# Transformer layer, one core: second turn of the maxima at tick 4, merged stack loads, first norm on GpSimd

### What does this kernel compute?

```python
def attn(x, Wqkv, Wo, bo):
    q, k, v = split_heads(x @ Wqkv)          # (B, 16, T, 16) each
    q, k = rope(q), rope(k)                  # pairs (2i, 2i+1) are rotated
    att = softmax(causal(q @ k.T * 16**-0.5))
    return merge_heads(att @ v) @ Wo + bo
def ffn(x):
    gf = global_net(x.mean(axis=1))          # three small layers
    out = x
    for _ in range(3):
        tf = sigmoid(gelu(gelu(gelu(out @ w1 + b1) @ w2 + b2) @ w3 + b3) @ w4 + b4)
        coupling = 0.1 + adaptive_range * (0.7*gf + 0.3*tf - 0.5) * 2
        out = out + coupling * twist(out)
    return out
x = x + attn(layernorm(x))
x = x + ffn(layernorm(x))
```

### Which lines change?

Group 1's turn goes from tick 7 to tick 4 (in the first frame it stays at 7), the third group's from 20 to 21, and the unit tables follow: group 1 is finished in tick 3 instead of tick 5. The q and k parts lie in DRAM by part, group, dimension and head, so that three loads, of K and Q each, take the place of six per group (Q is read as a broadcast of one part). The first norm's scaling goes from ACT to POOL. The eviction of heads into osb waits only for the store of the half that it overwrites. In the ffn, units move behind the second layer's matmul, ahead of the third layer's.

```diff
-Q_PARTS = [0, 0, 1, 1, 0, 2]
-K_PARTS = [0, 1, 0, 1, 2, 0]
+Q_PARTS = [0, 0, 0, 1, 1, 2]
+K_PARTS = [0, 1, 2, 0, 1, 0]
...
-         7: ("turn", NOW, 1), ... 16: ("v", NEXT, 3), ... 20: ("turn", NOW, 3), 21: ("y", PAST, 0), 22: ("y", PAST, 1), ...
+         4: ("turn", NOW, 1), ... 20: ("v", NEXT, 3), 21: ("turn", NOW, 3), 22: ("y", PAST, 0), 24: ("y", PAST, 1), ...
...
+BANK7_0 |= {7: ("turn", NOW, 1), 27: ("turn", NOW, 3), 34: ("xn", LATER, 0), 35: ("xn", LATER, 1),
...
-UNITS_F = {(1, 0): 3, (4, 0): 0, (1, 1): 1, (2, 0): 1, (3, 0): 2}
+UNITS_F = {(1, 0): 3, (4, 0): 0, (1, 1): 0, (2, 0): 3, (3, 0): 1}
...
-UNITS_L = [2, 3, 4, 6, 1, 4, 5, 1, 1, 6, 1, 6, 8, 0, 2, 2, 7, 6, 5, 2]
-UNITS_T = [7, 2, 3, 8, 0, 4, 0, 0, 9, 0, 1, 7, 1, 2, 4, 4, 8, 5, 5, 4]
+UNITS_L = [7, 1, 5, 4, 0, 5, 4, 2, 0, 8, 1, 4, 6, 2, 6, 2, 6, 5, 5, 1]
+UNITS_T = [8, 4, 4, 6, 0, 7, 0, 0, 7, 0, 1, 6, 1, 2, 3, 5, 6, 4, 4, 4]
...
+BANDS = [(0, 3), (3, 5), (5, 6)]
-OUT_STORE, RES_LOAD, BO = 27, 30, 32
+OUT_STORE, RES_LOAD, BO = 29, 32, 35
...
-        q_dram = nc.dram_tensor("q_parts_dram", (C, 3, T), BF16, kind="Internal").ap()
+        q_dram = nc.dram_tensor("q_parts_dram", (3, NG, D, HG, T), BF16, kind="Internal").ap()
...
-                for r in bands:
-                    for st, dram, part in ((KS, k_dram, K_PARTS[r]), (QS, q_dram, Q_PARTS[r])):
-                        src = dram[g * HG * D:(g + 1) * HG * D, part, :]
-                        sp.dma_start(st[D * r:D * (r + 1), g, :, :],
-                                     src.rearrange("(j d) t -> d j t", d=D)).then_inc(stk[g], 16)
+                first, last = bands
+                rows = slice(D * first, D * last)
+                sp.dma_start(KS[rows, g, :, :],
+                             k_dram[K_PARTS[first]:K_PARTS[last - 1] + 1, g]).then_inc(stk[g], 16)
+                sp.dma_start(QS[rows, g, :, :], q_dram[Q_PARTS[first], g].unsqueeze(0)
+                             .to_broadcast([last - first, D, HG, T])).then_inc(stk[g], 16)
...
+            def apply1(b, t):                                             # on POOL
+                pool.wait_ge(n1_rs, 2 * (b + 1))
+                g.tensor_scalar(xn[:, t], xn[:, t], mv[:, 0, t, 0:1], rstd[:, 0, t:t + 1],
+                                ALU.subtract, ALU.mult).then_inc(n1, 1)
...
-                if live(b + LATER) and APPLY <= t < APPLY + TB:           # on ACT
-                    apply(b + LATER + 1, 0, xn, t - APPLY, n1_rs, n1)
...
-                if c == 0:
-                    for m, (of, _) in enumerate(STORES.values()):
-                        if of == (g - 1) % NG and (g > 0 or live(b - 1)):
-                            act.wait_ge(o_st[m], 16 * (b + (g > 0)))
+                for m, (of, q) in enumerate(STORES.values()):
+                    if of == (g - 1) % NG and (g > 0 or live(b - 1)) and q.start <= c * CW < q.stop:
+                        act.wait_ge(o_st[m], 16 * (b + (g > 0)))
...
-                    v.stream_shuffle(swp[:], raw[:, (8 * b + u) % 3], [d ^ 1 for d in range(32)]).then_inc(v_ord, 1)
+                    v.stream_shuffle(swp[:], raw[:, (8 * b + u) % 3], [d ^ HG for d in range(32)]).then_inc(v_ord, 1)
...
-                    pe.wait_ge(stk[g], 16 * 2 * len(Q_PARTS) * (n // AB + 1))
+                    pe.wait_ge(stk[g], 16 * 2 * len(BANDS) * (n // AB + 1))
```

More of the change, by code:

```diff
@@ L57 @@
 PAST, NOW, NEXT, LATER = -1, 0, 1, 2
[L60 to L65, removed]
+BANK7 = {0: ("rope", NEXT, 0), 1: ("v", NEXT, 0), 3: ("rope", NEXT, 1), 4: ("turn", NOW, 1), 5: ("wo", PAST, 0),
+         6: ("rope", NEXT, 2), 8: ("wo", PAST, 1), 9: ("rope", NEXT, 3), 10: ("v", NEXT, 1), 11: ("wo", PAST, 2),
+         12: ("wo", PAST, 3), 13: ("v", NEXT, 2), 14: ("ln2", PAST, 0), 15: ("ln2", PAST, 1), 18: ("ln2", PAST, 2),
+         19: ("ln2", PAST, 3),
+         20: ("v", NEXT, 3), 21: ("turn", NOW, 3), 22: ("y", PAST, 0), 23: ("rope", NEXT, 4), 24: ("y", PAST, 1),
+         25: ("y", PAST, 2), 26: ("rope", NEXT, 5), 27: ("y", PAST, 3), 29: ("rope", NEXT, 6), 32: ("rope", NEXT, 7),
          34: ("turn", NEXT, 0), 35: ("xn", LATER, 0), 36: ("xn", LATER, 1), 37: ("xn", LATER, 2),
          38: ("xn", LATER, 3)}
-BANK7_0 = {t: use for t, use in BANK7.items() if t not in (20, 34, 35, 36)}
-BANK7_0 |= {27: ("turn", NOW, 3), 34: ("xn", LATER, 0), 35: ("xn", LATER, 1), 36: ("turn", NEXT, 0)}
+BANK7_0 = {t: use for t, use in BANK7.items() if t not in (4, 21, 34, 35, 36)}
+BANK7_0 |= {7: ("turn", NOW, 1), 27: ("turn", NOW, 3), 34: ("xn", LATER, 0), 35: ("xn", LATER, 1),
+            36: ("turn", NEXT, 0)}
 def live(b):
@@ L190, in sem @@
             return ctx.enter_context(nc.semaphore(name))
-        q_dram = nc.dram_tensor("q_parts_dram", (C, 3, T), BF16, kind="Internal").ap()
-        k_dram = nc.dram_tensor("k_parts_dram", (C, 3, T), BF16, kind="Internal").ap()
+        q_dram = nc.dram_tensor("q_parts_dram", (3, NG, D, HG, T), BF16, kind="Internal").ap()
+        k_dram = nc.dram_tensor("k_parts_dram", (3, NG, D, HG, T), BF16, kind="Internal").ap()
         o_dram = nc.dram_tensor("heads_dram", (H, 32, T), F32, kind="Internal").ap()
@@ L221, in program @@
         rstd = sb("rstd", [P, 2, TB])
-        shift_n = sb("shift_n", [P, 2, TB])
+        shift2 = sb("shift2", [P, TB])
         raw = sb("raw", [P, 3, CW])
@@ L368, in store_parts @@
                 sp.wait_ge(rp_p2, 8 * b + u + 1)
-                sp.dma_start(dram[tile * P:(tile + 1) * P, :, c * CW:(c + 1) * CW],
-                             parts[:, u % 2]).then_inc(p_st[u % 2], 16)
+                dst = dram[:, 2 * tile:2 * tile + 2, :, :, c * CW:(c + 1) * CW]
+                sp.dma_start(dst.rearrange("p g d j t -> (g d j) p t"), parts[:, u % 2]).then_inc(p_st[u % 2], 16)
             def load_stack(b, g, bands):
@@ L429, in tick @@
                     if first <= t < first + 3 and live(b + whose):
-                        load_stack(b + whose, g, (2 * (t - first), 2 * (t - first) + 1))
+                        load_stack(b + whose, g, BANDS[t - first])
                 if t == OUT_STORE and live(b + PAST):
@@ L463, in _, with root, std1, std2 @@
             pool.wait_ge(w_ld, 16 * 11)
-            def std(count, n, blocks, mv_ready, rs_ready):
-                pool.wait_ge(mv_ready, count + 1)
+            def root(n, blocks, rs_ready, done):
                 r = rstd[:, n, blocks]
                 g.tensor_scalar(r, mv[:, n, blocks, 1], EPS, None, ALU.add).then_inc(rs_ready, 1)
-                pool.wait_ge(rs_ready, 4 * count + 1)
+                pool.wait_ge(rs_ready, done + 1)
                 g.tensor_tensor(r, r, power[:, blocks], ALU.pow).then_inc(rs_ready, 1)
[L471 to L475, removed]
+            def std1(b):
+                pool.wait_ge(n1_mv, b + 1)
+                root(0, slice(0, TB), n1_rs, 2 * b)
+            def apply1(b, t):
+                pool.wait_ge(n1_rs, 2 * (b + 1))
+                g.tensor_scalar(xn[:, t], xn[:, t], mv[:, 0, t, 0:1], rstd[:, 0, t:t + 1],
+                                ALU.subtract, ALU.mult).then_inc(n1, 1)
+            def std2(b, c):
+                n, blocks = 2 * b + c, slice(4 * c, 4 * c + 4)
+                pool.wait_ge(n2_mv, n + 1)
+                root(1, blocks, n2_rs, 4 * n)
+                pool.wait_ge(n2_rs, 4 * n + 2)
+                g.tensor_tensor(shift2[:, blocks], mv[:, 1, blocks, 0], rstd[:, 1, blocks], ALU.mult)\
+                    .then_inc(n2_rs, 1)
+                pool.wait_ge(n2_rs, 4 * n + 3)
+                g.tensor_scalar(shift2[:, blocks], shift2[:, blocks], -1.0, None, ALU.mult).then_inc(n2_rs, 1)
             def rope(b, t):
@@ L522, in tick @@
                     causal(b, t)
-                if live(b) and BO <= t < BO + TB:
-                    n = t - BO
+                if live(b) and BO <= t < BO + TB // 2:
                     pool.wait_ge(r_ld, 16 * (b + 1))
-                    g.tensor_tensor(res[:, n], res[:, n], bo_s[:], ALU.add).then_inc(r_bo, 1)
+                    for n in (2 * (t - BO), 2 * (t - BO) + 1):
+                        g.tensor_tensor(res[:, n], res[:, n], bo_s[:], ALU.add).then_inc(r_bo, 1)
                 if live(b + PAST) and t in LN2_RSTD:
-                    c = LN2_RSTD[t]
-                    std(2 * (b + PAST) + c, 1, slice(4 * c, 4 * c + 4), n2_mv, n2_rs)
+                    std2(b + PAST, LN2_RSTD[t])
                 if live(b + LATER) and t == RSTD:
-                    std(b + LATER, 0, slice(0, TB), n1_mv, n1_rs)
+                    std1(b + LATER)
+                if live(b + LATER) and APPLY <= t < APPLY + TB:
+                    apply1(b + LATER, t - APPLY)
                 if live(b + NEXT):
@@ L591, in split @@
                     a.activation(parts[:, u % 2, 1], raw[:, (8 * b + u) % 3], ACT.Copy).then_inc(rp_p1, 1)
[L593 to L596, removed]
             def norms(b, t):
@@ L600, in norms @@
                     n, f = LN2_APPLY[t], b + PAST
+                    act.wait_ge(n2_rs, 4 * (2 * f + n // 4 + 1))
```

(15 more changed lines are left out.)

### Where does the old version spend its time?

One profiled execution on the slowest core, in us unless ns is written; L12 is line 12 of the kernel. 1 busy time (PEld: TensorE's weight loads), 2 busy tenths in 40 slices (PEclk: granted clock), 3 DMA queues, 4 the chain that ended last, 5 costly groups with the idle time before them and its releaser, 6 DMA issues.

```text
span 1861.9 us, 25697 instructions
## 1 busy us (share of the span) xinstructions
PE 1578.7 (85%) x8384; PEld 660.8 (35%) x8384; DVE 1238.7 (67%) x3476; ACT 1090.8 (59%) x2167; POOL 585.9 (31%) x878
## 2 busy tenths in 40 slices
PE   3479798898889988898888988898898998698866
PEld 1123233443334333443334333443334432243232
DVE  2388587668866787577876687667875678476123
ACT  2136476655856477565756467665766566465733
POOL 3534253401633035411543026420534026110300
PEclk9679899999999999999999999999999999899978
DMA  2716725342373235441373234650463223500300
GB/s 83 124 39 93 127 69 91 77 80 33 109 110 72 46 82 107 91 89 24 113 108 75 51 66 105 102 97 13 115 101 78 41 59 104 81 24 1 104 12 23
DMA packets 103030, 140.57 MB, mean 75 GB/s; under 512 B 14192, under 2 KB 66544, under 8 KB 102896
## 3 DMA queue, kind: packets, MB, share of 16 engines
q1 hardware_dynamic: 102896, 138.92, 37.8%
HBM read 87.23 MB, written 50.86 MB: 74 GB/s over the span
## 4 chain that ended last, share of the span: by engine, by line
PE 58%; DMA 11%; ACT 10%; DVE 9%; POOL 6%; issue 4%; SPq 2%; ACTq 0%; POOLq 0%; DVEq 0%
PE ps L848 56%; DMA heads_dram<-osb 4%; ACT prob L621 4%; DMA recip_dram<-den 4%; DVE ps L741 3%; DVE mx L745 2%; DMA xn<-in_x 2%; ACT prob L674 1%; POOL raw L486 1%; DMA QS<-shp 1%; POOL rot L494 1%; ACT osb L613 1%; PE ps L902 1%; POOL prob L514 1%; POOL res L526 1%
## 5 line engine op out<-in xcount | busy, mean ns | idle before, releaser
L621 ACT ACTIVATE prob<-ps 128x512 f32<-128x512 f32 (+1 forms) x1280 | 645.0, 560 | 201.1 <-PE ps L848 197.7
L741 DVE CUSTOM_DVE_ANT_0 ps<-ps,mask 128x128 f32<-128x128 f32 (+3 forms) x1024 | 481.8, 515 | 294.5 <-PE ps L848 293.0
L848 PE MATMUL ps<-KS,QS 96*128 96x512 bf16 (+3 forms) x1536 | 465.8, 340 | 65.4 <-DVE mx L741 20.8
L848 PE MATMUL ps<-QS,KS 99*128 99x512 bf16 (+3 forms) x1536 | 443.9, 340 | 82.8 <-ACT prob L621 43.0
L514 POOL TENSOR_SCALAR_AFFINE_SELECT prob<-prob 128x256 f32<-128x256 f32 (+1 forms) x384 | 190.6, 499 | 983.5 <-ACT prob L621 983.0
L745 DVE TENSOR_REDUCE mx<-ps 128x1 f32<-128x512 f32 x512 | 326.4, 684 | 90.9 <-PE ps L848 89.4
L848 PE MATMUL ps<-prob,V 128*32 128x512 f32 (+3 forms) x3072 | 327.5, 514 | 48.1 <-ACT osb L613 35.6
L848 PEld LDWEIGHTS ps<-KS,QS 96*128 96x128 bf16 x1536 | 141.3, 99 | 420.9 <-DVE mx L741 164.3
L848 PEld LDWEIGHTS ps<-QS,KS 99*128 99x128 bf16 x1536 | 142.8, 100 | 289.7 <-ACT prob L621 166.7
L848 PE MATMUL ps<-oT,w_s 128*128 128x512 f32 x384 | 188.5, 614 | 0.0
L848 PE MATMUL ps<-prob,w_s 64*128 64x256 f32 (+2 forms) x576 | 159.4, 478 | 25.1 <-ACT prob L674 24.2
(11 more groups left out here) (86 smaller groups left out, 1455.5 us busy)
## 6 DMA issues: line engine op xcount, KB each, us to landing
KS<-k_parts_dram SPq DMA_DIRECT2D x192, 128.0 KB, 7.2
QS<-q_parts_dram SPq DMA_DIRECT2D x192, 128.0 KB, 7.7
q_parts_dram<-parts SPq DMA_DIRECT2D x32, 384.0 KB, 3.3
k_parts_dram<-parts SPq DMA_DIRECT2D x32, 384.0 KB, 2.9
heads_dram<-osb SPq DMA_DIRECT2D x24, 512.0 KB, 3.8
xn<-in_x SPq DMA_DIRECT2D x8, 1024.0 KB, 8.3
res<-in_x SPq DMA_DIRECT2D x8, 1024.0 KB, 6.9
out_y<-res SPq DMA_DIRECT2D x8, 1024.0 KB, 8.3
```

The source lines that it names most:

```text
L621: a.activation(prob[:, buffer(b, step, pair), h % 2, 0:w], ps[:, s_bank(n), 0:w], ACT.Exp, scale=float(D) ** -0.5).then_inc(s_free, 1)
L741: v.tensor_tensor_reduce(out=bank, in0=bank, in1=mask[:, off:off + w], scale=1.0, scalar=NEG, op0=ALU.add, op1=ALU.max, accum_out=mx[:, g ...
L848: return t_.matmul(dst, lhsT, rhs, start=first, stop=last)
```

### How fast was the old version?

| | before |
|---|---|
| median of 3 runs | 1863.67 us |
| the profiled execution, its time | 1863.64 us |
| the profiled execution, its span | 1861.9 us |
| PE busy | 1578.7 us (85%) |
| DVE busy | 1238.7 us (67%) |
| ACT busy | 1090.8 us (59%) |
| POOL busy | 585.9 us (31%) |
| chain that ended last: PE / DMA / ACT / DVE | 58% / 11% / 10% / 9% |
| KS and QS stack loads | 192 + 192, 128 KB each, landing after 7.2 and 7.7 us |
| first norm, its 64 scalings on ACT (128x256) | 617 ns each, median |

### Faster or slower?

Run time went up by 11.3%.

The changed kernel takes 2074.66 us (median of four runs, 2066.12 to 2077.74) against 1862.98 us for the kernel before: 1.1128 times as long, with a 95% interval of 1.1089 to 1.1168. That is 212 us slower where 34 us faster was forecast.

A forecast was written before the change was run, and what follows sets the result against it. PE, busy 85% of the span, was taken to bound the kernel, so gains lay in its waits. The terms 24 + 8 + 5 + 4 + 2 - 9 = 34 us led to 1830 us, range 1806 to 1853.

The forecast's parts named there:

- should shrink with half as many DMAs to issue: In the ramp, PE's single 18.4 us wait for the first stack shrinks with half the DMAs: 5 us gained.
- The other side: Merged loads land much later than 7 us, group 2's first units wait some 6 us per batch: 1875 us; slower, chance 0.09.
- The turn at tick 4: At group 1's first score, SP stores the maxima before the reciprocals' wait; of PE's 32.6 us wait, 24 us goes.
- Eviction by half: At the eviction of osb, the wait behind the store of the last group's second half falls away: 8 us gained.
- Units ahead of layer 3: In the ffn, they cover part of PE's 24.2 us wait for the second layer's gelu: 4 us gained.
- The first norm on POOL: Frees ACT in eight ticks of each frame, about even in the ramp: 2 us gained.
- The new waits: Group 2's units, coming three ticks sooner, cause new waits: 9 us set against the gains.

### Why was the prediction wrong?

**The main cause.** The merging of the stack loads made the loss. Each load with three or two parts has the parts outermost and ran on three or two of the 16 DMA engines: in the ramp (the start of the run) the DMA share was 0.18 to 0.19 and then 0.14, at up to 79 and at 55 GB/s, against 1.09 and 125 GB/s before. The packet count fits: the 128 loads of three or two parts come with 1728 packets under 512 B fewer than the same loads with their rows turned, 13 or 14 fewer each. Transfers issued right behind such loads waited for them: in one middle frame the 8 KB store of the maxima took 25.11 us in the chain instead of 2.81, the store of heads 27.36 instead of 10.83. PE's waits for stacks and maxima rose by 195.8 us, beside a loss of 212 us. Turning the rows of the same six loads, dimension outermost, took the kernel from 2074.66 to 1850.67 us; the merged loads alone, put into the kernel before with the layout that they need, took it to 2082.20 us.

**The failed step: "should shrink with half as many DMAs to issue: 5 us".** That is what the merged loads were to save in the ramp. They were priced by their number, as if SP's issuing were the limit, and what they do to the other transfers of the queue was put at nothing. The ramp's wait for the stacks, 18.4 us before, became two waits of 42.7 us in all in the first 210 us, and over the whole span the waits for stacks and maxima grew by 195.8 us. Fewer loads did help once they were spread over 16 engines: with the rows turned, six loads per group left 40.1 us of waits for the stacks (17.3 in the ramp), where one load per part left 70.7 (21.5 in the ramp), in a kernel that was about 26 us slower. What had to be read was how a load is spread: the bytes per outermost entry, and how many entries there are.

**The other side was named, and undersized.** Merged loads that land late were the rival, at 6 us in each of seven batches, 1875 us in all. Its reason was three times the bytes in one DMA, and that was not it: with the rows turned the same 384 KB landed after 5.8 us (K) and 7.6 us (Q). And it took the loads to delay only the units that read them. In the changed kernel PE waited 13.1 to 19.8 us for a stack in each of the seven later frames, and other transfers were late too: waits for the stacks came to 161.2 us, for the maxima to 85.6 us. PE also came back from a stop at the lower clock (granted clock 0.50 to 0.51 from 612 to 630 us in one frame), and its busy time rose by 25.5 us over the span. That the clock made this rise is not shown: with the merged loads alone in the kernel before, the mean clock was as low (0.899) and the busy time rose by 10.4 us. The price of a slow transfer was paid here by transfers right behind it as well.

**The turn at tick 4: 24 us forecast.** The maxima's store was to go out sooner and land at once. In the changed kernel nothing came of it: in a middle frame SP issued the store 36 us after the frame's first load, where the kernel before with the merged loads alone, its turn still at tick 7, issued it after 58 us; but it landed 62.5 us after that load, and 61.3 us there, as its earlier place is right behind the loads of group 3. With the rows turned PE's wait for the maxima fell from 32.6 to 5.4 us, which looks like the forecast and is in part luck: in the same frames PE had just waited 22.8 us in all for group 2's stack. With one load per part and group 2's units back at tick 8, that wait was all but gone, and the wait for the maxima was 26.1 us, the turn still at tick 4. In one middle frame with the rows turned, the three stores took 8.5 to 10.1 us to land, against 2.4 to 2.8 before. So no gain of 24 us is shown; no run moved the turn alone.

**Eviction by half: 8 us forecast.** The wait fell by 14.6 us, from 35.6 to 21.0, with a longest of 0.7 us instead of 7.6. This held even with the slow loads, while the kernel before with the merged loads alone, which waits for the stores of both halves, lost 131.0 us there. No run changed this wait alone.

**Units ahead of layer 3: 4 us forecast.** The wait for the second layer's gelu fell by 15.2 us, from 24.2 to 9.0, more than forecast; the 4 us were to be net of waits uncovered elsewhere, which no run separates.

**The first norm on POOL: 2 us forecast.** With one load per part, putting the norm back on ACT took the kernel from 1884.06 to 1880.35 us, 3.7 us with overlapping ranges, so no gain is shown from the move and no loss beyond that. POOL took 1219 ns for a 128x256 scaling where ACT took 617 ns.

**The new waits: 9 us forecast.** This term was too small even with good loads. With the rows turned, group 2's first units at tick 5 still waited 22.8 us for their stack (40.1 less the ramp's 17.3), PE's waits for VectorE's maxima rose by 13.7 us (40.3 to 54.0), for ACT's exponentials by 8.5 us (43.0 to 51.5), and those with no releaser shown by 5.3 us. So 56 us of gains on three waits (27.2 for the maxima, 13.8 for the eviction, 15.2 for the gelu) left about 13 us in the traced spans (1861.9 to 1848.5 us), and 7 us by the medians of runs made side by side (1858.08 to 1850.67 us, a ratio of 0.9943 to 0.9986). Where each part has its own load, moving group 2's units back to tick 8 took 48.4 us off the waits for the stacks and gave back 39.0 us as waits for the maxima's store and for VectorE. PE follows VectorE and ACT closely here, so a wait that is taken from PE partly turns up at the next of them. That last reading is drawn from the waits; no run made VectorE faster to test it.

### What carries over to other kernels?

Before several DMAs are merged into one, look at the outermost dimension of both sides: with 16 entries there the load of this case ran at a DMA share near 1, with three or two at 0.19 or 0.14. Check that share in a stretch where little else moves. Over the whole span a lower share alone says little: it fell from 37.8% to 31.3% with the rows turned and did no harm. Together with a larger DMA part in the chain (11% to 22%) and small transfers that land late, it pointed here to loads on too few engines. Price a slow transfer by what is issued behind it on the queue too, and price a removed wait by how far the next engine is behind.

### What did the runs show of the hardware?

- At a DMA share of 0.19, that of three engines, the ramp moved 79 GB/s (26 GB/s each), and at 0.14, near that of two, 55 GB/s; at a share of 1.09 with loads of 16 rows it moved 125 GB/s, 8 GB/s for each of 16. So loads on 3 engines of 16 cost far less than 16/3 in rate; the loss was larger than the rate alone tells, as transfers behind them were late too.
- With the same six loads spread by dimension over 32 and 48 rows, the ramp's second group moved 166 to 191 GB/s at a share of 1.06 to 1.08, more than 16-row loads at a share of 1.09 (127 to 130 GB/s at the same stage before). The length of the runs in memory is not it: with one load per part and the same 8 KB runs, that stage moved 125 GB/s at a share of 1.08. The destination rows that are written by a load, or the number of loads, may matter; no run separated these.
- SP's issue of a DMA, 0.63 us at the median for a merged K load, took up to 20.57 us (in the ramp, behind seven earlier DMAs, the merged loads among them).
- The packet counts fit one packet under 512 B for each load and each engine that it runs on: 3072 for 192 loads of 16 outermost rows, and 1728 fewer when 128 of 192 loads have three or two outermost entries instead of 16.
